# VectorE instead of GpSimd makes the low parts of W_out, and the first pair's O parts move behind the second copy of turned P

**Trace summary.** One profiled execution on the slowest core, in us unless ns is written; L12 is line 12 of the kernel. 1 busy time (PEld: TensorE's weight loads), 2 busy tenths in 40 slices (PEclk: granted clock), 3 DMA queues, 4 the chain that ended last, 5 costly groups with the idle time before them and its releaser, 6 DMA issues.

```text
span 1716.5 us, 68504 instructions
## 1 busy us (share of the span) xinstructions
PE 1686.7 (98%) x28703; PEld 1245.0 (73%) x28703; DVE 1144.8 (67%) x4071; ACT 977.7 (57%) x3550; POOL 426.6 (25%) x484
## 2 busy tenths in 40 slices
PE   9999999999999999999999999999999999999996
PEld 7778888877887887666766767666766677766664
DVE  5777777777777777466666666666666666666665
ACT  5777777777777776244444444444444444444444
POOL 4544444444444443011111111111111111111111
PEclk9999999999999999999999999999999999999999
DMA  6142222222222216344343343433434434334331
GB/s 229 23 120 58 58 53 50 51 51 50 50 51 50 50 39 132 107 82 85 77 85 77 75 85 72 85 78 76 85 76 77 82 73 85 77 77 86 69 69 24
DMA packets 270524, 127.80 MB, mean 74 GB/s; under 512 B 140076, under 2 KB 255480, under 8 KB 270216
## 3 DMA queue, kind: packets, MB, share of 16 engines
q1 hardware_dynamic: 268832, 122.82, 34.0%
q10 hardware_dynamic: 1384, 0.60, 0.1%
HBM read 72.82 MB, written 50.33 MB: 72 GB/s over the span
## 4 chain that ended last, share of the span: by engine, by line
PE 93%; POOL 2%; DVE 2%; issue 1%; ACT 1%; DMA 1%; SPq 0%; POOLq 0%; DVEq 0%
PE ps L777 38%; PE ps L748 19%; PE ps L509 14%; PE ps L586 6%; PE ps L622 5%; PE ps L567 4%; PE ps L601 3%; PE ps L548 1%; POOL rq L1389 1%; PE ps L609 1%; DMA wstage<-in_L_cond_W_qkv_dram 1%; ACT P L1199 0%; POOL wo_l L1432 0%; PE ps L676 0%; DVE v L1069 0%
## 5 line engine op out<-in xcount | busy, mean ns | idle before, releaser
L777 PE MATMUL ps<-whh,hT 128*32 128x192 f32 x16384 | 713.0, 326 | 11.8 <-DVE hT L1095 11.8
L777 PEld LDWEIGHTS ps<-whh,hT 128*32 128x32 f32 x16384 | 497.1, 110 | 208.7 <-DVE hT L1095 80.5
L1324 ACT ACTIVATE v<-ps 128x128 f32<-128x128 f32 x512 | 139.0, 272 | 432.0 <-PE ps L777 432.0
L748 PE MATMUL ps<-wih,x1T 128*32 128x256 f32 x6144 | 376.7, 379 | 0.7 <-ACT x1T L1218 0.7
L1458 POOL TENSOR_TENSOR outG<-hG,GI 128x128 f32<-128x128 f32 x256 | 117.2, 458 | 908.7 <-DVE hG L1088 908.7
L1069 DVE SCALAR_TENSOR_TENSOR v<-v,ps 128x64 f32<-128x64 f32 x512 | 113.3, 221 | 274.9 <-ACT v L1324 274.9
L748 PEld LDWEIGHTS ps<-wih,x1T 128*32 128x32 f32 x6144 | 200.1, 110 | 106.1 <-ACT x1T L1218 0.9
L1199 ACT ACTIVATE P<-ps,nmx 128x256 f32<-128x256 f32 x496 | 229.2, 483 | 0.4 <-DVE nmx L863 0.4
L1332 ACT ACTIVATE v<-v 128x64 f32<-128x64 f32 x512 | 131.1, 256 | 106.4 <-DVE v L1074 106.0
L1389 POOL TENSOR_TENSOR rq<-msq,mh 128x16 f32<-128x16 f32 x64 | 185.8, 2904 | 5.3
L863 DVE TENSOR_REDUCE nmx<-ps 128x4 f32<-128x1024 f32 x128 | 156.2, 1220 | 26.8 <-PE ps L567 26.8
(11 more groups left out here) (124 smaller groups left out, 2028.5 us busy)
## 6 DMA issues: line engine op xcount, KB each, us to landing
gscr<-nat SPq DMA_DIRECT2D x96, 256.0 KB, 2.8
GI<-gscr SPq DMA_DIRECT2D x124, 192.0 KB, 4.9
xres<-in_x_dram SPq DMA_DIRECT2D x32, 256.0 KB, 2.9
xscr<-x1s SPq DMA_DIRECT2D x32, 256.0 KB, 2.0
xblk<-x1s SPq DMA_DIRECT2D x128, 64.0 KB, 2.5
GI<-xscr SPq DMA_DIRECT2D x128, 64.0 KB, 2.5
out_dram<-outG SPq DMA_DIRECT2D x128, 64.0 KB, 2.2
x1n<-xblk SPq DMA_DIRECT2D x124, 64.0 KB, 2.4
```

The source lines that it names most:

```text
L748: last = pe.matmul(F[G % 2][q, n], x1T[:, tt % 2, j, c, :], wih[:, c, g * D + 256 * half:g * D + 256 * half + 256], start=(c == 0), stop=( ...
L777: last = pe.matmul(ps[32 * j:32 * j + 32, q, 0:192], hT[:, 32 * c:32 * c + 32], whg[:, c, :, 128 * j + 64 * q:128 * j + 64 * q + 64], star ...
L1324: s.activation(v_rz[:, q, :], ps[:, q, 64:192], ACT.Tanh, scale=0.5).then_inc(s_tr, 1)
```

**Timings so far.**

| What | Value |
|---|---|
| median of three runs | 1719.4 us |
| profiled execution, its own time | 1718.29 us |
| span of the profile, mean granted clock | 1716.5 us, 0.998 |
| TensorE busy | 1686.7 us (98%) |
| VectorE busy | 1144.8 us (67%) |
| ScalarE busy | 977.7 us (57%) |
| GpSimd busy | 426.6 us (25%) |
| TensorE waits for `msp` and for `raw` in 40 to 200 us | 2.5 us and 1.2 us, once each |
| VectorE's `oh` cast and `ol` subtraction, median of 64 | 283 ns and 426 ns |
| GpSimd's scaling of the third batch's x blocks (L1372) | at 64.94 us, 1.90 us |

**Task.**

```python
def rms(x, g): return x * rsqrt(mean(x * x, -1) + 1e-6) * g

scale, shift = split(cond[:, None, :] @ W_emb + b_emb, 2)
xn = rms(x, g_norm) * (1 + scale) + shift
q, k, v = heads(xn @ W_qkv)                 # 16 heads of 32
q, k = rms(q, g_q), rms(k, g_k)
o = softmax(q @ k.T * 32 ** -0.5) @ v       # 16 x 256 x 512
x = x + o + o @ W_out                       # W_out is 512 x 512

h = cond
for t in range(256):
    i_r, i_z, i_n = split(x[:, t] @ W_ih + b_ih, 3)
    h_r, h_z, h_n = split(h @ W_hh + b_hh, 3)
    r, z = sigmoid(i_r + h_r), sigmoid(i_z + h_z)
    h = (1 - z) * tanh(i_n + r * h_n) + z * h
    hs[t] = h
return x + hs
```

**Patch.** The four subtractions that make `wo_l` go from GpSimd to VectorE, two behind the inverse sums of the second pair and two behind those of the third, with a semaphore of their own. In the second pair (p = 1) `high(0)` and `low(0)` come behind `keep_turned_p(3)`, so `x_mean(2)` and that copy come ahead of them.

```diff
+        s_wl = sem("wo_low_parts")
...
                 if (b, i) == (0, 0):
-                    pe.wait_ge(s_wi, 2 * KC)
+                    pe.wait_ge(s_wl, KC)
...
+            def wo_low(c):
+                v.wait_ge(s_woh, 1)
+                v.tensor_tensor(wo_l[:, c, :], wout[:, c, :], wo_h[:, c, :].bitcast(F32), ALU.subtract).then_inc(s_wl, 1)
...
-                if p and n < NB:
+                if p > 1 and n < NB:
                     high(p - 1)
                     low(p - 1)
                 if w == 1 and m < NB:
                     x_mean(m)
                 keep_turned_p(2 * p + 1)
-                if p == NP - 1:
+                if p in (1, NP - 1):
                     high(p - 1)
                     low(p - 1)
...
+                if b == 0 and w in (1, 2):
+                    wo_low(2 * w - 2)
+                    wo_low(2 * w - 1)
                 if b and w == 1:
                     out_sum(b - 1, 1)
...
                 rsqrt(n, 0, 1)
                 rsqrt(n, 1, 1)
-                if b == 0:
-                    g_.wait_ge(s_woh, 1)
-                    for c in range(KC):
-                        g_.tensor_tensor(wo_l[:, c, :], wout[:, c, :], wo_h[:, c, :].bitcast(F32), ALU.subtract).then_inc(s_wi, 1)
                 if m < NB:
                     scale_blocks(m)
```

**Forecast.** TensorE was taken to set the attention's pace, nearly gapless. Gains of 3.0 and 1.2 us less losses of 0.9 and 0.3 us gave 3.0 us, from 1719.4 to 1716.4 us, 8 in 10 between 1714.9 and 1718.6.

**Outcome.** Run time stayed within half a per cent, down by 0.18%.

The changed kernel takes 1716.47 us (median of 20 runs, 1715.59 to 1717.8) where the kernel before takes 1719.46 us (20 runs beside it); the ratio is 0.9982 with an interval of 0.9975 to 0.9989. That is 3.0 us less, 0.18%, inside the band "within 0.2%".

What follows compares the result with a forecast made beforehand.

Steps and rivals of the forecast that it cites:

- the band "within 0.2%": Whole kernel: a time within 0.2% of the kernel before, given a chance of 0.55.
- The scores behind the second pair's product with V: TensorE in the second pair: scores wait only for the exponentials and start at about 62.2 us, 3.0 us earlier.
- The wait of 1.16 us ahead of the turn of q: TensorE before q of the next batch: the inverse root comes some 4 us earlier, so the 1.16 us go.
- VectorE's two subtractions ahead of the scaling of O: Second pair: TensorE waits for scaled O in mid turn of P, counted as 0.9 us lost.
- neither case: Wait for scaled O: 0.4 us, or 1.5 us if GpSimd's 1.90 us scaling of x blocks stretches the moved O parts.
- The third pair: Two subtractions of about 0.6 us each on VectorE in the third pair cost about 0.3 us.
- The step that failed: TensorE's first gap (2.52 us) and half clock vanish, gaining 3.0 us; GpSimd's earlier inverse root gains another 1.2 us.
- the first two terms: The gains in the sum: 3.0 us from scores starting earlier, 1.2 us from the vanished wait for normalized q.
- A second step: GpSimd: without the four subtractions ahead of it, the inverse root of q comes some 4 us earlier.
- The slower case: VectorE runs late for several pairs, with new TensorE clock drops: 1720.5 us; slower by over 0.2% had chance 0.05.

**Why the prediction was right in its number and wrong in a reason.**

**The time.** 1716.4 us was forecast, 3.0 us less than before, and 1716.47 was measured, 3.0 us less, with a ratio of 0.9982 (0.9975 to 0.9989). Likeliest was a change within 0.2%, and it came.

**The main cause.** GpSimd's four subtractions for the low part of W_out (5.64 us together) stood ahead of its scaling of the x blocks and of its inverse root for the next batch's q (2.90 us), and TensorE can't turn (transpose) that q before VectorE has multiplied it by the root. Taken out of that place, they let the turn come 3.09 us earlier, counted from the first pair's product with V (16.05 us behind it instead of 19.14). The engine doesn't matter for it: with the four left on GpSimd, but placed behind that root, the kernel took 1716.78 us against 1720.18 before, and with them on VectorE and nothing else changed, 1717.17 us against the same 1720.18.

**What was forecast in size and came.** The scores behind the second pair's product with V were to start 3.0 us earlier, held by the exponentials; they start 3.06 us earlier, behind a wait of 0.40 us for them. The wait of 1.16 us ahead of the turn of q was to go; 0.28 us are left. VectorE's two subtractions ahead of the scaling of O were to make TensorE wait 0.9 us, as a middle between 0.4 and 1.5; it is 0.80 us. That this fits is luck, since neither case came: the high and low parts of the first pair's O (the cast and the subtraction that were moved) took 0.28 and 0.42 us and were not stretched. What came on top of the 0.4 was, by an estimate from the rows (0.4 + 0.36 us), another instruction: VectorE's copy of the inverse sums, which took 0.65 us instead of 0.29 beside GpSimd's scaling of the x blocks. With the two parts of O left where they were, the wait was 0.79 us. The third pair was to lose 0.3 us, and it lost 0.25 (from the turn of q to the fourth pair's product, 15.48 instead of 15.23 us).

**The step that failed: that TensorE's first gap and the slow clock behind it were worth 3.0 us by themselves, and GpSimd's earlier root another 1.2.** Before the change TensorE stood idle for 2.52 us until VectorE had read the sums of x, worked the next 2.94 us at a granted clock of 0.50, and later waited 1.16 us for the normalized q. These were not two gains. Both gaps lay ahead of one event that GpSimd's chain had fixed, so that what is saved at the first is only waited at the second. With the parts of the first pair's O moved behind the second copy of turned P, and the subtractions still on GpSimd, the first gap of 2.52 us was gone, the second grew from 1.16 to 4.30 us, the turn of q stayed (19.23 us behind the first pair's product with V) and the kernel took 1721.79 us against 1720.18. With 20 transposes that nobody reads put into the first gap, the clock stayed at 1.00 behind it and the next product with V took 1.08 instead of 1.94 us; the turn of q stayed again (19.18 us), and the time did not fall: 1720.47 against 1720.18. (In that trace a slow clock came behind the second gap instead, so the time is the weaker evidence of the two.) The sum came out because "3.0 earlier, 1.2 of waiting gone, 0.9 of new waiting" is a count of TensorE's time up to the turn of q, and that event did move: the count put it 3.3 us earlier, and GpSimd's chain let it come 3.09 us earlier. That the two are so near is in part chance. As reasons, the first two terms would have called the move of the parts of O a gain by itself. It is none: with the subtractions moved to VectorE and the parts of O where they were, the kernel is 3.0 us faster than before, the whole of what the change gives.

**A second step, in the size and in the way.** The inverse root of q was to come some 4 us earlier and came 3.1 us earlier. GpSimd's work ahead of it (the inverse root of the sums, then the scaling of the x blocks) does start 4.12 us earlier (7.28 instead of 11.40 us behind the first pair's product with V), right behind VectorE's read of the sums. But 1.0 us is lost again on the way: the scaling took 2.07 us instead of 1.90, the small instruction that prepares the root's input 0.73 instead of 0.20 and the root 3.21 instead of 2.90, the last two beside VectorE's new subtractions. The new place of the first pair's O parts (the high and low part) pays for itself there and no more: with them left in front of the read of the sums, GpSimd's work started 0.16 us later (7.44 us), the scaling took 1.90 us again, and the root ended at the same 15.16 us (15.17 in the changed kernel). So the price of VectorE's work reached TensorE through GpSimd, and the 0.80 us that TensorE waited for the scaled O were hidden ahead of that root, not a term of their own. With no subtractions anywhere (the high part multiplied in place of the low one) the two took 0.20 and 2.90 us, the root came 0.84 us earlier and the kernel took 1715.68 us against 1719.88, 4.2 us less. With only the scaling of O put ahead of the first two subtractions, they started 0.03 us behind the start of GpSimd's root instead of beside the instruction ahead of it; the root again took 2.90 us, and the kernel took 1716.22 us against 1719.88, 3.7 us less.

**The slower case** needed VectorE to run late for several pairs with new falls of the clock. VectorE did run late in the third pair, by the 0.25 us above, but in the traces TensorE was busy all the time from 80 to 400 us at a granted clock of 1.00, as before.

**What to carry to other kernels.**

When an engine waits twice in short succession, look up what fixed the later event before pricing the earlier wait: if the chain of waits runs past the first gap on another engine, closing that gap, or mending the slow clock behind it, can only lengthen the second: here the turn of q stayed at 19.2 us both times. Ask of a block of one-time work on a slow helper engine not only which engine should do it, but what stands behind it in that engine's order: here the new place alone, without any change of engine, gave as much as the change (3.4 us against 3.0, within the noise). And price work moved to VectorE also by what it does to GpSimd's short instructions that start beside it.

**What the runs showed of the hardware.**

VectorE and GpSimd held each other up, but only for some instructions. Beside GpSimd's four subtractions (1.28 to 1.72 us each), VectorE's multiplication of two SBUF tensors took 1.69 us instead of 0.68, a cast from SBUF to SBUF 1.35 instead of 0.28 and a subtraction of 256 columns 1.37 instead of 0.43. The three ended 0.55, 0.15 and 0.28 us behind the end of the GpSimd subtraction that was under way when they started, as if they had waited for it; with only the parts of O moved, the cast started 0.20 us before such an end and took 0.35 us. A copy out of PSUM (0.68 us) and a reduction (0.67 us) beside the same block took their usual time. The other way, GpSimd's instruction of 0.20 us took 0.73 when it started 0.01 us behind VectorE's subtraction.

GpSimd's inverse root held up nobody for its length, although it takes 2.90 us. It took 3.21 us when a subtraction of VectorE's was under way at its start (the changed kernel). It kept the 2.90 us when it started 0.03 us ahead of VectorE's two subtractions, and they took 1.33 instead of 1.28 us. In the kernel before, the root ran from 54.76 to 57.66 us, and in the middle of it VectorE's multiplication of the same kind and shape as the one stretched to 1.69 us beside a subtraction took its usual time:

```profile
56.03 0.68 DVE L838 TENSOR_TENSOR raw<-raw,rq 128x512 f32<-128x512 f32 x1
```

By the Trainium skill, "GPSIMD Engine Reference", section "Specifications", GpSimd shares its SBUF interfaces with VectorE and contends with instructions that have two SBUF inputs or run in a two-port mode. Beside GpSimd's subtractions the trace agrees for the multiplication and the subtraction, which have two SBUF inputs; in which mode the cast ran it does not show. Beside the root it does not agree: the 0.68 us above is the time of an instruction with two SBUF inputs, and it decides.

The granted clock stood at 0.50, the lower of TensorE's two levels (1.2 GHz), behind a gap of 2.52 us and behind one of 4.30 us, and at 0.52 in the 3.5 us behind one of 2.54 us; it stayed at 1.00 behind gaps of 1.16 and 1.51 us. Whether a slow clock costs anything depended on what came next: in the kernel before it was swallowed by a wait; behind the 4.30 us gap, where none followed, the third pair's product with V came 2.2 us later (26.28 instead of 24.10 us behind the first pair's).
